# The interaction of a CIN tower in three fp32r passes instead of one fp32 product

### What does this kernel compute?

```python
e = jnp.stack([tbl_0[ids[:, 0]], ..., tbl_38[ids[:, 38]]], axis=1)      # 512 x 39 x 16
def _cin(inputs, weights):
    X0 = inputs; Xi = inputs; res = []
    for W in weights:                                                  # W0 1521x128, W1 4992x128
        z = jnp.einsum('bmd,bnd->bdmn', X0, Xi)
        Xi = jnp.einsum('bdp,po->bod', z.reshape(..., M0 * mi), W)
        res.append(Xi)
    return jnp.sum(jnp.concatenate(res, axis=1), axis=-1)
h = jnp.concatenate([z, dense_ctx], axis=1)
h = jnp.maximum(h @ W_top1 + b_top1, 0.0)
h = jnp.maximum(h @ W_top2 + b_top2, 0.0)
y = h @ W_top3
```

### Which lines change?

x1 is kept as two fp32r tensors, an upper part (ScalarE's copy from PSUM, rounded to fp32r) and the remainder (VectorE's subtraction). The turned embeddings are split in the same way, and VectorE spreads both parts. TensorE computes remainder times upper, upper times remainder and upper times upper, added up in PSUM. The ring of right factors has 7 places instead of 9.

```diff
-NR = 9
+NR = 7
@@ scalar
             def take_x1(q):
                 act.wait_ge(s_l1, (q + 1) * CHUNKS)
-                nc.scalar.copy(x1_sb[q % 2][:, :, :],
-                               x_bank(q)[:, :].rearrange("p (j o) -> p j o", j=SUB)).then_inc(s_x1, 1)
+                if q >= 2:
+                    act.wait_ge(s_z, (q - 1) * SUB)
+                nc.scalar.copy(x1_hi[q % 2][:, :, :],
+                               x_bank(q)[:, :].rearrange("p (j o) -> p j o", j=SUB)).then_inc(s_x1_hi, 1)
@@ vector
-            def spread(q, j):
-                if j == 0:
-                    dve.wait_ge(s_m, q + 1)
-                if q >= 2:
-                    dve.wait_ge(s_z, (q - 2) * SUB + j + 1)
-                e_m = turn_bank("e", q, 0)[:, j * NF:(j + 1) * NF].unsqueeze(1)
-                nc.vector.tensor_tensor(diag[q % 2][:, j, :, 0:NF], e_m.to_broadcast([P, BB, NF]),
-                                        own[:, :].unsqueeze(2).to_broadcast([P, BB, NF]),
-                                        ALU.mult).then_inc(s_diag, 1)
+            def rest_x1(q):
+                dve.wait_ge(s_x1_hi, q + 1)
+                nc.vector.tensor_tensor(x1_lo[q % 2][:, :, :], x_bank(q)[:, :].rearrange("p (j o) -> p j o", j=SUB),
+                                        x1_hi[q % 2][:, :, :].bitcast(F32), ALU.subtract).then_inc(s_x1_lo, 1)
+
+            def spread(q):
+
+                e_ps = turn_bank("e", q, 0)[:, 0:SUB * NF]
+                e_lo = turn_bank("e", q, 0)[:, SUB * NF:2 * SUB * NF]
+                dve.wait_ge(s_m, q + 1)
+                nc.vector.tensor_copy(e_hi[:, :], e_ps).then_inc(s_e_hi, 1)
+                dve.wait_ge(s_e_hi, q + 1)
+                nc.vector.tensor_tensor(e_lo, e_ps, e_hi[:, :].bitcast(F32), ALU.subtract).then_inc(s_e_lo, 1)
+                rest_x1(q)
+                dve.wait_ge(s_e_lo, q + 1)
+                for j in range(SUB):
+                    if q >= 2:
+                        dve.wait_ge(s_z, (q - 2) * SUB + j + 1)
+                    for there, e, done in ((diag_hi, e_ps, s_diag_hi), (diag_lo, e_lo, s_diag)):
+                        nc.vector.tensor_tensor(there[q % 2][:, j, :, 0:NF],
+                                                e[:, j * NF:(j + 1) * NF].unsqueeze(1).to_broadcast([P, BB, NF]),
+                                                own[:, :].unsqueeze(2).to_broadcast([P, BB, NF]), ALU.mult).then_inc(done, 1)
@@ tensor
             def interact(q, j):
                 if j == 0:
-                    pe.wait_ge(s_x1, q + 1)
+                    pe.wait_ge(s_x1_lo, q + 1)
                 pe.wait_ge(s_diag, q * SUB + j + 1)
-                nc.tensor.matmul(take_turn("z", q, j)[:, 0:BB * MX], x1_sb[q % 2][:, j, :],
-                                 diag[q % 2][:, j, :, :].rearrange("p b m -> p (b m)"),
-                                 start=True, stop=True).then_inc(s_z, 1)
+                z = take_turn("z", q, j)[:, 0:BB * MX]
+                hi, lo = (there[q % 2][:, j, :, :].rearrange("p b m -> p (b m)") for there in (diag_hi, diag_lo))
+                nc.tensor.matmul(z, x1_lo[q % 2][:, j, :], hi, start=True, stop=False)
+                nc.tensor.matmul(z, x1_hi[q % 2][:, j, :], lo, start=False, stop=False)
+                nc.tensor.matmul(z, x1_hi[q % 2][:, j, :], hi, start=False, stop=True).then_inc(s_z, 1)
```

More of the change, by code:

```diff
@@ L139, in cin_tower @@
         right = [right_all[:, 2 * p:2 * p + 2, :] for p in range(NR)]
-        x1_sb = [sb(f"x1_sb{p}", [P, SUB, O]) for p in range(2)]
-        diag = [sb(f"diag{p}", [P, SUB, BB, MX]) for p in range(2)]
+        x1_hi = [sb(f"x1_hi{p}", [P, SUB, O], F32R) for p in range(2)]
+        x1_lo = [sb(f"x1_lo{p}", [P, SUB, O], F32R) for p in range(2)]
+        e_hi = sb("e_hi", [P, SUB * NF], F32R)
+        diag_hi = [sb(f"diag_hi{p}", [P, SUB, BB, MX], F32R) for p in range(2)]
+        diag_lo = [sb(f"diag_lo{p}", [P, SUB, BB, MX], F32R) for p in range(2)]
         z_sb = [sb(f"z_sb{p}", [P, MX, TILE]) for p in range(2)]
@@ L206, in cin_tower @@
         s_l1 = sem("s_l1")
-        s_x1 = sem("s_x1")
+        s_x1_hi = sem("s_x1_hi")
+        s_x1_lo = sem("s_x1_lo")
+        s_e_hi = sem("s_e_hi")
+        s_diag_hi = sem("s_diag_hi")
+        s_e_lo = sem("s_e_lo")
         s_m = sem("s_m")
@@ L468, in _ @@
             for p in range(2):
-                nc.vector.tensor_copy(diag[p][:, :, :, NF:MX],
+                nc.vector.tensor_copy(diag_hi[p][:, :, :, NF:MX],
                                       own[:, :].unsqueeze(1).unsqueeze(3).to_broadcast([P, SUB, BB, 1]),
                                       ).then_inc(s_ones, 1)
+                nc.vector.tensor_scalar(diag_lo[p][:, :, :, NF:MX],
+                                        own[:, :].unsqueeze(1).unsqueeze(3).to_broadcast([P, SUB, BB, 1]),
+                                        0.0, None, ALU.mult).then_inc(s_ones, 1)
             dve.wait_ge(s_ps_onehot, 1)
@@ L498, in _ @@
                     if q > 0 and i == 0:
-                        for j in range(SUB):
-                            spread(q - 1, j)
+                        spread(q - 1)
                     if i == 0 and turns_first(q):
@@ L505, in _ @@
                     multiply(c + 3)
-            for j in range(SUB):
-                spread(GS - 1, j)
+            spread(GS - 1)
         @block.tensor
@@ L536, in layer1 @@
                 if i == 0 and q >= 2:
-                    pe.wait_ge(s_x1, q - 1)
+                    pe.wait_ge(s_x1_lo, q - 1)
                 pe.wait_ge(s_prod, c + 1)
@@ L617, in _ @@
             pe.wait_ge(s_ident, 16)
-            pe.wait_ge(s_ones, 2)
+            pe.wait_ge(s_ones, 4)
             pe.wait_ge(s_wr_d, KT)
```

### What does the profiler show before the change?

How to read it: one execution, slowest core, us unless ns; L and a number is a source line. 1 busy time by engine, 2 the same in 40 slices (tenths; PEclk the granted TensorE clock), 3 DMA queues, 4 the chain that set the end, 5 groups by cost and what they waited for, 6 DMA issues and landing times.

```text
span 301.5 us, 4273 instructions
## 1 busy us (share of the span) xinstructions
PE 238.9 (79%) x1730; PEld 215.2 (71%) x1730; DVE 118.6 (39%) x173; ACT 90.8 (30%) x153; POOL 148.8 (49%) x160
## 2 busy tenths in 40 slices
PE   0889200429996199999959899999698999998997
PEld 0378100429895199989959789998688899997796
DVE  0849200115775035586123475261434474230200
ACT  1300103200246114431351434223533422223503
POOL 4777777777777777777777777730000000000000
PEclk9999755557999579999998999999799999999999
DMA  6830000047774026777002776600067661000000
GB/s 197 366 91 9 7 7 8 7 145 215 226 222 120 7 57 210 220 221 225 7 7 66 231 217 215 201 4 2 0 197 225 202 222 50 2 0 2 0 0 2
DMA packets 22085, 33.23 MB, mean 110 GB/s; under 512 B 5626, under 2 KB 8250, under 8 KB 21938
## 3 DMA queue, kind: packets, MB, share of 16 engines
q1 hardware_dynamic: 17074, 31.67, 31.6%
q0 software_dynamic: 4992, 1.29, 4.7%
HBM read 6.10 MB, written 0.00 MB: 20 GB/s over the span
## 4 chain that ended last, share of the span: by engine, by line
PE 59%; POOL 25%; issue 9%; ACT 5%; DMA 1%
PE bank L542 28%; POOL emb L281 25%; PE bank L568 11%; PE bank L558 9%; PE bank L529 3%; ACT ext L301 3%; PE bank L585 2%; ACT z_sb L325 2%; PE bank L550 1%; PE bank L578 1%; PE bank L577 1%; DMA emb<-in_tbl,ids 1%; DMA ids<-in_ids 1%; PE bank L663 1%; PE bank L592 1%
## 5 line engine op out<-in xcount | busy, mean ns | idle before, releaser
L281 POOL DMA_INDIRECT emb<-in_tbl,ids x156 | 148.6, 953 | 50.0 <-issue 47.2
L542 PE MATMUL bank<-wr,right 117*128 117x128 f32 x768 | 95.2, 279 | 0.7 <-DVE right L425 0.7
L542 PEld LDWEIGHTS bank<-wr,right 117*128 117x128 f32 x768 | 92.4, 196 | 2.9 <-DVE right L425 1.0
L425 DVE TENSOR_TENSOR right<-right,bank 117x1024 f32<-117x1024 f32 x48 | 57.7, 1213 | 21.0 <-DMA right<-turned 20.9
L325 ACT COPY z_sb<-bank 128x320 f32<-128x320 f32 x64 | 40.5, 725 | 61.9 <-PE bank L558 61.2
L435 DVE TENSOR_TENSOR diag<-bank,own 128x312 f32<-128x312 f32 x64 | 26.4, 474 | 63.5 <-PE bank L550 63.5
L529 PE MATMUL bank<-ident,ext 128*123 128x128 f32 x64 | 13.6, 398 | 39.1 <-ACT ext L303 39.1
L529 PEld LDWEIGHTS bank<-ident,ext 128*123 128x123 f32 x64 | 12.5, 295 | 39.7 <-issue 39.7
L558 PE MATMUL bank<-diag,x_sb 128*128 128x320 f32 x128 | 40.0, 436 | 0.9 <-issue 0.7
L568 PEld LDWEIGHTS bank<-z_sb,w 128*128 128x128 f32 x312 | 37.5, 192 | 2.7 <-ACT z_sb L325 0.6
L568 PE MATMUL bank<-z_sb,w 128*128 128x128 f32 x312 | 39.1, 278 | 0.4 <-ACT z_sb L325 0.4
(11 more groups left out here) (52 smaller groups left out, 94.5 us busy)
## 6 DMA issues: line engine op xcount, KB each, us to landing
right<-turned SPq DMA_DIRECT2D x96, 234.0 KB
left<-turned SPq DMA_DIRECT2D x48, 78.0 KB
emb<-in_tbl,ids POOLq DMA_INDIRECT x156, 2.4
w<-in_w SPq DMA_DIRECT2D x1, 2496.0 KB, 9.3
wt<-in_wt SPq DMA_DIRECT2D x2, 512.0 KB
right<-in_w SPq DMA_DIRECT2D x1, 448.0 KB, 3.1
right<-in_w_mirror SPq DMA_DIRECT2D x1, 448.0 KB, 4.2
ids<-in_ids SPq DMA_DIRECT2D x1, 78.0 KB, 2.2
```

The source lines that it names most:

```text
L281: nc.gpsimd.indirect_dma_start(out=emb[:, t % NE, f * D:(f + 1) * D], out_offset=None, in_=A[f"tbl_{f}"], in_offset=bass.IndirectOffsetOnA ...
L425: nc.vector.tensor_tensor(right[rc % NR][0:R], right[rc % NR][0:R], ps_left[q % 2][0:R, :].unsqueeze(1).to_broadcast([R, 2, COLS]), ALU.mu ...
L542: last = nc.tensor.matmul(x[:, j * O:(j + 1) * O], prod[:, j * P:(j + 1) * P], wr[0:r, k, :], start=(k == 0 and j == 0), stop=(k == KT - 1 ...
```

### What were the times without the change?

| | |
|---|---|
| time, median of 3 runs | 304.13 us (303.97 to 304.56) |
| time of the profiled execution | 303.41 us |
| its span | 301.5 us |
| granted TensorE clock, mean | 0.909 of full speed |
| TensorE busy, matmuls | 238.9 us (79%) |
| VectorE busy | 118.6 us (39%) |
| ScalarE busy | 90.8 us (30%) |
| GpSimd busy (gathers) | 148.8 us (49%) |

### Did it help?

Change in run time: +1.1%.

The changed kernel took 306.37 us (median of 4 runs, 305.55 to 308.30), the kernel before 304.05 us (median of 4, 301.16 to 304.56). The ratio is 1.0111, with a 95% interval of 1.0066 to 1.0157: slower by 1.1%. The profiled execution took 305.55 us, with a span of 303.7 us against 301.5 us.

The account below looks back on a forecast made before the run. Gathers were taken to bound the kernel to near 103 us, TensorE from 104.15 us on. The terms -6.2 + 0.4 + 1.0 + 1.5 = -3.3 us gave 300.8 us, 8 in 10 between 298.0 and 304.0.

Parts of the forecast that it names:

- Where the path runs: Gathers set the pace until the second tile's turning at 104.15 us; from there the chain runs almost wholly through TensorE.
- The saving of an interaction: On TensorE, three fp32r matmuls of 320 columns take 0.42 us instead of 0.54 us: 0.12 us saved each.
- The interactions counted on: The 52 behind the second tile's turning save 6.2 us, about 0.4 us of it lost at z copies and dense layers.
- small waits: VectorE then needs some 9 us a group, as much as TensorE in groups without layer 2: 1.0 us allowed.
- The end: In the last group nothing hides VectorE's work: spreads end near 286.3 us, not 283.2; last z copy about 1.5 us later.
- The burst itself: VectorE's work for a group grows from 1.65 us to about 4.7 us, mostly hidden.
- The other side: VectorE's burst at each group's head holds up interactions or products 0.4 us in 12 groups: 304.6 us or more; slower 0.11.
- The ring of 7: With 7 places the transfers still run over two groups ahead, at no cost.

Follow-up runs that it names:

- an idle stretch of 4.05 us: The kernel before with eight additional VectorE additions, result not read, ahead of the last group's spreads: 309.96 us, ratio 1.0189.
- One wait of 1.64 us: The kernel before with four additional VectorE additions, result not read, ahead of the last group's spreads: 305.47 us, ratio 1.0079.

### Why was the prediction wrong?

The forecast was 300.8 us (298.0 to 304.0) and faster; 306.37 us was measured. The main cause of the slowdown is the last group of samples: nothing hides VectorE's longer burst of work there (splitting the embeddings and x1, and eight spreads instead of four), TensorE waits for it, and with these waits its clock is set to half for some 10 us. With the last group alone put back to fp32, the kernel took 300.47 us against 303.14 us before the change; with the same three TensorE passes in every group, but no remainders computed in the last one, 300.81 us against 304.28 us, where the full change took 306.31 us beside it. In what follows, the small turning is TensorE's turning of one group's embeddings, which VectorE then spreads; layer 2 is the sum over the fields; spans and stages are those of one profiled execution of each kernel.

- **Where the path runs.** The forecast took the gathers as the bound up to the second tile's turning, and TensorE from there on. That held: this turning started at 104.01 us against 104.15 us.
- **The saving of an interaction.** Three fp32r passes of 320 columns were estimated at 0.42 us against 0.54 us for fp32. Measured at full clock they take 0.15 us each, 0.44 us, so 0.10 us is saved and not 0.12 us.
- **The interactions counted on.** The forecast counted 52 of them, 6.2 us. In the profiled execution those behind the third tile's turning gave 3.1 us. Those between the second tile's turning and the third's gave nothing: VectorE waited for a transfer, multiplied, and began its burst late, and TensorE idled 1.94 us. The forecast had allowed 1.0 us of small waits in all, and had compared the burst only with a group in which VectorE is free at its start. In a second profiled execution the clock was halved behind that wait, and the stage took 55.07 us instead of 52.86 us.
- **The end.** The burst's exposure was forecast at 1.5 us; from the last small turning to the last layer 2 it grew by 2.71 us, from 5.01 to 7.72 us. The burst itself was no longer than forecast (4.39 us against about 4.7). But the forecast left 1.25 us between its end and that of the last copy of z, enough for one interaction and its copy, and two interactions stood there. The third of the four writes to the place in PSUM from which VectorE reads the turned embeddings, so it waited for all eight spreads: it began at 282.92 us, though its own factors were there at 282.00 us. With the waits filled by matmuls, and so at full clock, it grew by 2.2 us, fillers included; the other 0.5 us is the half clock.
- **The step that failed.** The sum treated the end's wait as time only, and priced what follows it at its old duration. In the changed kernel the granted clock was 0.59 from 280 to 286 us and 0.56 from 286 to 292 us, and the 78 untouched records of the last layer 2 took 11.65 us, in the second profiled execution 11.53 us, instead of 8.98 us. That is 2.7 us no term of the forecast had. It came with the waits: filling them with six matmuls of 192 columns brought the records back to 8.97 us, although that is more work, and so did leaving out the remainders of the last group, which took the waits away and left TensorE's instructions as they were.
- **The other side.** The strongest way to a slower kernel was put at 304.6 us, through small waits in every group. The time went there, and further, but not that way: in the two stages from the third tile's turning to the last small turning the burst hid, and they became 1.43 and 1.69 us shorter.
- **The ring of 7** was said to cost nothing. Put alone into the kernel before, it gave 304.00 us against 303.14 us once (ratio 1.0091) and 303.50 us against 304.28 us once (ratio 0.9965). In its two traces VectorE waited for transfers 19.5 and 18.9 us, no longer than the 20.9 us before, and their spans, 299.4 and 301.4 us, differ by the clock behind a wait that the kernel before has as well. No loss is shown, and a few tenths of a per cent stay open.

With the measured terms: -3.2 us up to the last small turning, +2.7 us to the last layer 2, +2.7 us in it, together +2.2 us, the difference of the two spans (303.7 and 301.5 us).

The Trainium skill, "TensorE: Matmul & The Clock Gate", Part 1, says that "the default state is throttled, and activity releases the throttle". The runs agree: half clock behind an idle stretch of 4.05 us, full clock where the waits were filled. By that sentence the price of a wait is not its length alone.

What stays open is why the changed kernel's waits weigh so much. The clock fell behind the first of them, of 0.80 us, in both profiled executions (at about 281 and at about 284 us), when no more than the first interaction's fp32r passes had run. So the later waits and the passes between them cannot have made it fall; they may have kept it low into the last layer 2, which was not tested. One wait of 1.64 us ahead of dense fp32 interactions left the clock full, and one of 4.05 us lowered it, but only until the last layer 2 began. Each of these delays was profiled in one execution, and the same wait can cost the clock in one execution and not in the next. The runs show that the burst is needed for the loss at the end, and that idle time without any fp32r pass can lower the clock.

### What carries over to other kernels?

Splitting a product into cheaper passes moves work to the engine that makes the parts. Price this burst at the one place where nothing runs beside it, the last group, and at a place where its engine comes late, and not only in the steady state, and count how many steps wait for its very end. Where TensorE would wait, even for under 1 us, price what follows at the lower clock too; the last group may keep the old form, which here turned 1% slower into 0.7% faster.

### What did the runs show of the hardware that was not expected?

- At full clock an fp32r pass of 128x320 took 0.147 us and an fp32 matmul of the same shape 0.54 us. At half clock the pass took 0.27 us.
- The clock's loss outlasts its cause: in the changed kernel the waits ended at 285.6 us, and the clock was at 0.56 from 286 to 292 us with TensorE busy all the time. It had fallen at about 281 us, behind a single wait of 0.80 us.
- Whether a wait of about 1.9 us costs the clock differs from one execution of the same program to the next: 1.00 behind a wait of 1.94 us, 0.66 behind one of 1.81 us at the same place. The wait of 3.13 to 3.14 us ahead of the fourth tile's turning, in programs that are the same up to there but for the length of the ring, left a clock of 1.00, 0.91, 0.84 or 0.83 from 200 to 220 us.
- One unaltered program (the kernel before with a ring of 7), in two comparisons with the same partner, came out at 1.0091 and 0.9965, each with an interval that excludes 1. A difference under 1% in this kernel needs the stages of the trace beside the ratio.
